# Cross-attention in one kernel: moving split, scaling and query copies between steps

### What does this kernel compute?

```python
q = split_heads(x @ Wq.T); k = split_heads(text @ Wk.T); v = split_heads(text @ Wv.T)
scores = einsum('bhsd,bhld->bhsl', q, k) * sm_scale
out = merge_heads(einsum('bhsl,bhld->bhsd', softmax(scores), v))
return out @ Wo.T + bo + x
```

### What was edited?

- wq's 16-bit halves (high on ScalarE, low on VectorE) are made in steps 11 to 15, not 12 to 16.
- The scaling of x's five chunks is cut in two. Two chunks are scaled at the end of ScalarE's work of step g = 1, three in step g = 2: there in front of the exponentials where the step is odd, and in front of the x_16 copies (and so of q_hi) where it is even.
- In odd steps with g = 2, q_hi is copied in front of the last exponentials; before, it came behind them.
- VectorE, even steps: the largest values (tops) are taken before the output tile is finished, and q_lo is made before wq's low half.
- The high parts of attn for the first tile (step 5) are made two before and three behind q_hi; for the last tile (step 39) one behind each exponential 0, 2 and 3, where all three stood behind exponential 3.
- TensorE, step 6: the first query matmuls stand behind the first scores and maxima.

```diff
     def wq_half_high_at(t, g):
-        return planned({12: (0,), 13: (1,), 14: (2,), 15: (3,), 16: (4,)}, t, g)
+        return planned({11: (0,), 12: (1,), 13: (2,), 14: (3,), 15: (4,)}, t, g)
...
-            def x_scale(t):
-                for c in range(G):
+            def x_scale(t, chunks):
+                for c in chunks:
...
+                n = nth(t, g)
+                first_split, last_split = n == G, n == NU - 1
+                if xt is not None and is_pair(n) and x_in_half(xt):
+                    x_scale(xt, range(2, G))
                 if exists(t):
                     exponentials(t, g, 0)
+                if last_split:
+                    attn_high(at, (0,))
+                if exists(t):
                     exponentials(t, g, 1)
...
+                if xt is not None and pair and exists(shift(t, g, 2)[0]):
+                    q_high(*shift(t, g, 2))
+                if last_split:
+                    attn_high(at, (1,))
                 if exists(t):
                     exponentials(t, g, 3)
                 behind_queries = pair and len(chunks) == G
-                if not early_attn and not behind_queries:
-                    attn_high(at, chunks)
+                if last_split:
+                    attn_high(at, (2,))
+                elif not early_attn and not behind_queries:
+                    attn_high(at, (0, 1) if first_split else chunks)
...
-                if x_scaled_at(t, g) is not None and not pair:
-                    x_scale(x_scaled_at(t, g))
                 if xt is not None and not pair:
+                    if x_in_half(xt):
+                        x_scale(xt, range(2, G))
                     x_high(xt, range(0, 4))
-                if exists(shift(t, g, 2)[0]):
+                if exists(shift(t, g, 2)[0]) and not (xt is not None and pair):
                     q_high(*shift(t, g, 2))
                 if xt is not None:
                     x_high(xt, (3, 4) if pair else (4,))
-                if x_scaled_at(t, g) is not None and pair:
-                    x_scale(x_scaled_at(t, g))
+                if x_scaled_at(t, g) is not None:
+                    x_scale(x_scaled_at(t, g), (0, 1))
+                if first_split:
+                    attn_high(at, range(2, G))
...
+                find_tops(t, g)
                 for tile in out_tiles(t, g):
                     finish_out(*tile)
-                find_tops(t, g)
-                wq_half_low(wq_half_high_at(t, g))
                 if exists(shift(t, g, 2)[0]):
                     q_low(*shift(t, g, 2))
+                wq_half_low(wq_half_high_at(t, g))
...
-                queries(0)
+                if n > FIRST_SUM:
+                    queries(0)
                 scores(t, g, 0, batch(t))
                 scores(t, g, 1, batch(t))
                 if has_max:
                     max_scores(max_t, max_g, 0, batch(max_t))
                     max_scores(max_t, max_g, 1, batch(max_t))
+                if n == FIRST_SUM:
+                    queries(0)
                 queries(1, 2)
```

### What did one profiled run look like?

How to read it: one execution, slowest core, us unless ns; L and a number is a source line. 1 busy time by engine, 2 the same in 40 slices (tenths; PEclk the granted TensorE clock), 3 DMA queues, 4 the chain that set the end, 5 groups by cost and what they waited for, 6 DMA issues and landing times. The chain is left out here.

```text
span 444.7 us, 7916 instructions
## 1 busy us (share of the span) xinstructions
PE 416.9 (94%) x2567; PEld 238.4 (54%) x2567; DVE 255.2 (57%) x518; ACT 299.5 (67%) x585; POOL 300.6 (68%) x266
## 2 busy tenths in 40 slices
PE   8999999799999869889999999989999999999597
PEld 6977756677676434344454444544444444444243
DVE  0364677365668675856486564846558474563723
ACT  1738978557577866668667975779577966867510
POOL 8437798879677865584848695678569674965620
PEclk9999999899999998989999999999999999999989
DMA  8998543456756473423563338425634357335103
GB/s 279 357 328 275 186 173 129 143 171 206 257 179 231 142 232 110 139 100 119 186 253 133 120 119 260 174 84 196 234 128 142 120 189 263 120 119 168 47 26 118
DMA packets 41928, 77.38 MB, mean 174 GB/s; under 512 B 5280, under 2 KB 6688, under 8 KB 41888
## 3 DMA queue, kind: packets, MB, share of 16 engines
q1 hardware_dynamic: 30944, 57.21, 37.2%
q10 hardware_dynamic: 10944, 19.67, 13.6%
HBM read 33.40 MB, written 10.49 MB: 99 GB/s over the span
## 5 line engine op out<-in xcount | busy, mean ns | idle before, releaser
L472 POOL TENSOR_TENSOR p_lo<-p_f,p_hi 77x512 f16<-77x512 f32 x160 | 183.2, 1163 | 103.2 <-ACT p_hi L622 102.1
L618 ACT ACTIVATE p_f<-ps_s 77x512 f32<-77x512 f32 x160 | 94.0, 588 | 60.4 <-PE ps_s L1104 59.3
L1037 PE MATMUL ps_q<-x,wq 128*128 128x512 f16 x375 | 95.2, 385 | 11.2 <-DVE wq L839 6.9
L1037 PE MATMUL ps_o<-attn,wo 128*128 128x512 f16 x420 | 98.1, 380 | 0.0
L622 ACT ACTIVATE p_hi<-ps_s 77x512 f16<-77x512 f32 x160 | 93.1, 582 | 0.0
L772 DVE TENSOR_REDUCE mx<-ps_m 128x4 fp32r<-128x308 f32 x160 | 68.5, 470 | 32.7 <-PE ps_m L1088 32.0
L1104 PE MATMUL ps_s<-q_packed,k_packed 128*77 128x512 f32 x160 | 68.7, 473 | 2.6 <-ACT p_hi L622 2.4
L1037 PEld LDWEIGHTS ps_o<-attn,wo 128*128 128x128 f16 x420 | 37.6, 98 | 47.2 <-issue 7.1
L1037 PEld LDWEIGHTS ps_q<-x,wq 128*128 128x128 f16 x375 | 32.3, 99 | 55.6 <-issue 14.1
L830 DVE SCALAR_TENSOR_TENSOR x_res<-ps_o,out_scale,x_res 128x512 f32<-128x512 f32 x28 | 21.0, 749 | 44.8 <-PE ps_o L1037 44.8
L479 POOL TENSOR_TENSOR attn<-attn 128x512 f16<-128x512 f32 x34 | 39.1, 1178 | 10.5 <-ACT attn L610 10.5
(11 more groups left out here) (142 smaller groups left out, 601.5 us busy)
## 6 DMA issues: line engine op xcount, KB each, us to landing
q_packed<-q_hi SPq DMA_DIRECT2D x80, 256.0 KB, 2.5
x_f<-in_x SPq DMA_DIRECT2D x45, 256.0 KB, 4.7
q_packed<-q_lo SPq DMA_DIRECT2D x40, 256.0 KB, 2.8
x_res<-in_x ACTq DMA_DIRECT2D x35, 256.0 KB, 2.7
out<-x_res ACTq DMA_DIRECT2D x35, 256.0 KB, 2.5
wq_sb<-in_wq SPq DMA_DIRECT2D x10, 320.0 KB, 4.4
wo_sb<-in_wo SPq DMA_DIRECT2D x10, 320.0 KB, 4.6
wk_sb<-in_wk SPq DMA_DIRECT2D x8, 320.0 KB, 5.8
```

What stands on the lines that cost most here:

```text
L472: nc.gpsimd.tensor_tensor(p_lo[:, n % 2, i, :], p_f[:, (HG * n + i) % PF, :], p_hi[:, n % 2, i, :], ALU.subtract).then_inc(plo_done, 1)
L618: nc.scalar.activation(p_f[:, (HG * n + i) % PF, :], ps_s[i % 2][0:L, :], ACT.Exp, scale=SCALE).then_inc(pf_done, 1)
L1037: last = nc.tensor.matmul(ps[:, :], w[:, k, P * c:P * (c + 1)], a[:, c, :], start=(c == 0 and n == 0), stop=(c == G - 1 and n == 2))
```

### What were the times without the change?

| what | value |
| --- | --- |
| time, median of 3 runs (lowest, highest) | 448.37 us (446.74, 451.39) |
| the profiled execution: its time, its span | 446.52 us, 444.7 us |
| TensorE (PE) busy | 416.9 us, 94% |
| GpSimd (POOL) busy | 300.6 us, 68% |
| ScalarE (ACT) busy | 299.5 us, 67% |
| VectorE (DVE) busy | 255.2 us, 57% |
| mean granted clock of TensorE | 0.985 |

### What happened to the run time?

The kernel now needs 3.9% less time.

The changed kernel takes 432.11 us (median of four executions, 431.14 to 432.71), beside 449.87 us for the kernel before on the same chip (446.74 to 451.39): a ratio of 0.9612, 95% interval 0.9549 to 0.9675. A second comparison on another chip gave 431.79 against 447.71 us, 0.9640 (0.9618 to 0.9663). Single executions of several kernels here took 6 to 9 us more than the others of the same kernel, for a reason that no trace shows, and the ratios leave them out.

The account below looks back on a forecast made before the run. TensorE was taken to bound the kernel, so only its standing or low-clock time could be regained. Terms of -6.5, -3, -2.5, -2.4, -1, +3 and -0.6 sum to -13.0: 448.4 to 435.4, put at 436 us, range 431 to 441.

Parts of the forecast that it names:

- the sum of -13.0: Whole kernel: -6.5 - 3 - 2.5 - 2.4 - 1 + 3 - 0.6 us, taken from 448.4 us.
- wq's low half a step sooner: Two stands, 6.9 us: the first loses 2.4, the second nearly 3.0, clock returns 1.7 each, VectorE retakes about 1 each; minus 6.5.
- The stand near the end: 4.6 us wait for the last tile's first attn chunk, copied earlier: minus 2.5, its low part still queuing behind VectorE work.
- The stand before step 6: Single 3.1 us wait for q_lo shrinks, three attn copies moving behind q_hi and scores going first: minus 3 with its clock.
- Scaling off the path in steps 16 and 26 and q_hi in front in steps 17 and 27: Five scalings no longer before q_hi in steps 16 and 26: minus 2.4 us; steps 17 and 27: minus 1.
- Taking the scaling off the path: Steps 16 and 26: five scalings, 0.63 us a chunk, no longer stand before q_hi; minus 2.4 us.
- the other half: Steps 17 and 27, where q_hi moves in front of the last exponentials: minus 1 us.
- Three scalings in front of q_hi in steps 12, 22 and 32: Three scalings (1.9 us) now before q_hi: plus 3 us in all, less 0.6 from relieving the steps before.
- The base: Starting time of 448.4 us for the kernel before; less 13 it gives 435.4, put at 436.
- The feared way to a slower kernel: Even-step delays and late odd-step exponentials open 2 to 3 us stands, low clock: 450 us; within 1% 0.05, slower 0.02.

### Why was the prediction right, and which terms were off?

The forecast was 436 us, range 431 to 441, and the measured 432.11 us lies in it, near the lower end. That the sum of -13.0 comes close to the 13.8 us of the profiled executions is partly luck: its terms missed by 0.5 to 2.2 us on both sides. The main cause of the outcome is that the long stands of TensorE are gone, four of 3.0 to 4.6 us, and with them most of the time at half clock: the three edits that shorten them (wq's halves a step sooner, the order of steps 5 and 6, the last tile's attn copies) alone brought 447.02 us to 433.44, and the rest of the change takes another 0.6 to 1.8 us off the profiled span. In the profiled executions idle time fell from 27.8 to 17.6 us and the busy time of the same 2567 matmuls from 416.9 to 413.3. In what follows a step's time runs from ScalarE's copy of the transposed maxima in the step before to the copy in the step itself, so q_hi and q_lo of the step before fall into it.

- *wq's low half a step sooner: two stands shrink, the clock comes back, VectorE takes a little back, 6.5 us less.* Right in kind, over 1 us too large in size. The first stand went from 3.96 to 1.62 us, ended by q_lo, where the forecast said q_lo would be next; the second, of 2.98 us, vanished; the waits for the maxima took back 1.3 us where 2 were forecast. But steps 14 and 16, which hold the two stands, gained 5.4 us (13.55 to 10.82 and 12.54 to 9.84). With that line changed alone the kernel took 442.0 us against 448.51, which is the forecast 6.5 us to the tenth, and that is luck: its profiled execution gained 4.0 us, and its steps account for 4.9. TensorE: Matmul & The Clock Gate in the Trainium skill (Part 1, HAM oscillation) tells of the same coupling, that a stand costs its own length and then the half-rate work behind it; the trace agrees (1.44 us for three matmuls behind the stand of 3.96 us, 0.82 behind that of 1.62).
- *The stand before step 6: 3 us less.* Right: step 6 alone gained 3.5 us, and 443.81 us against 448.51 with only that part. Of this, 1.9 us are length (a stand of 3.08 us, now one of 1.20, in which the scores wait), and the rest is that no slow matmuls followed.
- *The stand near the end: 2.5 us less, as chunk 0's low part still queues behind other VectorE work.* This term failed in size: from the last copy of the maxima to the end the kernel took 4.66 us less (37.44 to 32.78). The copy came forward by 3.3 us against VectorE's work and brought the subtraction behind it, which makes the low part, forward by only 1.1 us; that queue was forecast. But the subtraction itself shrank from 3.49 to 1.66 us, and with GpSimd's attn subtractions held back in the kernel before it took 1.27 us: it had been slowed by GpSimd's subtractions beside it, which was written in the old timeline (3.49 us, where GpSimd takes 1.16 us for one of the same shape) and was not read there. So the stand fell from 4.58 to 1.61 us. The other 1.7 of the 4.66 us are the clock, which now stayed up for the last tiles; with a stand of 2.36 us, in the kernel with GpSimd held back, it did not. The GPSIMD Engine Reference of the Trainium skill (Specifications) says that GpSimd's SBUF interfaces are shared with VectorE, and contended when a VectorE instruction has two SBUF inputs; this subtraction has two, and the trace agrees, 3.49 against 1.27 us.
- *Scaling off the path in steps 16 and 26 and q_hi in front in steps 17 and 27: 3.4 us less.* Nearly right in total, 2.8 us in steps 17, 18, 27 and 28, but the halves were off. Taking the scaling off the path was to give 2.4 us and gave 1.2 (17 and 27; the two stands it could shorten were only 0.93 and 1.18 us long), and the other half was to give 1 us and gave 1.6 (18 and 28). By the kernel with the scaling in one piece, the split is worth 1.5 us of the 2.8. Of the rest, 0.2 us come with wq's schedule (step 17 took 11.25 us with it alone), and 1.1 us fall in 18 and 28, behind q_hi's new place; no run changed that place alone.
- *Three scalings in front of q_hi in steps 12, 22 and 32: 3 us more, less 0.6.* Right: steps 13, 23 and 33 took 4.8 us more and steps 12, 22 and 32 took 1.9 us less, which is 2.9 us where 2.4 were forecast. No other step behind step 5 became longer by more than 0.1 us. Against the scaling in one piece they cost 1.9 us, of which 1.5 in steps 12 and 13, where the low clock followed the stand of 1.52 us in both profiled executions. So the split as a whole gives nothing that these runs can show: 431.79 us with it, 431.65 without.
- *Left out of the sum:* q_lo in front of wq's low half in even steps. Step 15 went from 11.36 to 10.50 us, and only where that order was changed; with wq's schedule alone it stayed at 11.37. The stand of 0.82 us at its start was not counted.
- *The base.* The sum of -13.0 was read from an execution of 446.5 us and taken from a median of 448.4. The profiled executions differ by 13.8 us, the medians by 17.8 on one chip, where two of the four executions of the kernel before took 451.4 us, and by 15.9 on another. The kernel before has executions from 446.5 to 452.2 us, at granted clocks of 0.985 down to 0.973, and the changed one lies at 431.1 to 432.7 us and 0.995 to 1.0, apart from one of 438.2. The forecast had no term for what the medians gained beyond the profiled pair, 2 to 4 us. Whether fewer stands made the executions more alike, or those near 452 us have the unknown cause of the one at 438.2, is not shown: none of them was profiled.

The feared way to a slower kernel, new stands of 2 to 3 us in six steps, did not come: the new ones are 1.1 to 1.5 us, in three steps.

### What carries over to other kernels?

For an engine that is 94% busy, price each stand by its length and by the slow work that follows it, then ask who releases it next; that gave the size of the stand before step 6 within half a microsecond, and of wq's two within about one. Look at the duration of each operation on the chain too, not only at when it starts: one that takes about three times as long as its like may have a neighbour to blame, and here moving it apart from that neighbour was worth more (1.8 us) than starting it sooner (1.1 us). Moving fixed work (here the scaling) from one step to another mostly moved the stand with it.

### What did the runs show of the hardware?

- A VectorE subtraction of two 128x512 operands in SBUF took 3.49 us with GpSimd's p_lo beside it for the first 0.7 us and GpSimd's subtractions of attn for the next 2.3, 1.66 us with p_lo beside it nearly throughout, and 1.27 us with p_lo for the first 0.7 us and then nothing.
- The same short stand was followed by the low clock in one execution and not in another. Step 27's first matmuls behind stands of 1.17 and 1.18 us, in the kernel with GpSimd held back and in the kernel before, whose code is the same there:

```profile
299.16 1.34 PE L1039 MATMUL ps_q<-x,wq 128*128 128x512 f16 x3 [1.17 <-DVE q_lo L763]
```

```profile
299.30 0.82 PE L1037 MATMUL ps_q<-x,wq 128*128 128x512 f16 x3 [1.18 <-DVE q_lo L761]
```

  The step took 13.32 us in the one and 11.68 in the other. The clock-gate page of the Trainium skill, TensorE: Matmul & The Clock Gate (Part 1, What's actually happening), calls the count of slow matmuls at a kernel's start variable from run to run; these rows show such a difference between two executions in the middle of a kernel. Why the clock fell behind this one and not that one stays open.
